# Graph convolutions: rows split into f16 parts tile by tile, with a scale from a bound

## The diff under test

Each layer's scale is computed from a bound on its rows. For the first layer the bound is 16 times the largest column sum of the absolute weights; for a later one it is taken from the largest high part of the layer before, that layer's largest absolute bias and the next weights' largest column sum. The high part is written by ScalarE out of PSUM, tile by tile, with the degree and the scale in one factor; the low part by VectorE out of PSUM, tile by tile. Both exist twice, for alternating layers. The last tile's turn and multiply stand inside the first sums of the next layer. GpSimd adds the identity to the counts' own block, which replaces the own row in `base`; the bias is added at the finish, and the last layer adds the residual in an operation of its own. `vector_scale` keeps its bit operations, and makes `there` and `back` as the degrees times the scale and its inverse.

```diff
...
+        if between is not None:
+            between(e)
         for t in range(T):
             e.tensor_scalar(self.dst[:, t, :], self.src[:, t, :], self.mv[:, t, 0:1], self.rs[:, t, 1:2],
...
+        self.hi, self.lo = ([k.sb(ctx, [P, T, D], f16) for _ in range(min(2, n))] for _ in range(2))
...
+    def gpsimd(self, e):
+
+        if self.loops:
+            e.tensor_copy(self.id16[:, :], self.k.ident[0:P, 0:P]).then_inc(*self.id_set.by())
+            e.wait_ge(*self.id_set.at(1))
+            for v in range(self.layers * T):
+                own = self.ads[v % self.RING][:, (v % T) * P:(v % T) * P + P]
+                e.wait_ge(*self.ad_in[v % self.RING].at(32 * (v // self.RING + 1)))
+                e.tensor_tensor(own, own, self.id16[:, :], ALU.add).then_inc(*self.looped.by())
+
+    def size(self, n):
+        return self.k.PS[:, (6, 7, 0)[n], 0:D]
+
+    def tensor_sizes(self, e):
+        for n in range(self.layers):
+            e.wait_ge(*self.sized.at(n + 1))
+            for h in range(2):
+                m = e.matmul(self.size(n), self.k.ones[:, :], self.sizes[n][:, h, :], start=h == 0, stop=h == 1)
+            m.then_inc(*self.size_full.by())
...
         if u >= 2:
-            e.wait_ge(*self.hs_out.at(u - 1))
+            e.wait_ge(*self.rest.at(u - 1))
...
     def tensor_sums(self, e, v, js):
         n, t = v // T, v % T
         if js[0] == 0:
-            e.wait_ge(*self.ad_in[v % self.RING].at(32 * (v // self.RING + 1)))
+            if self.loops:
+                e.wait_ge(*self.looped.at(v + 1))
+            else:
+                e.wait_ge(*self.ad_in[v % self.RING].at(32 * (v // self.RING + 1)))
             if v >= 2:
                 e.wait_ge(*self.finished.at(v - 1))
         for j in js:
-            if t == 0 and j % 5 == 0:
-                e.wait_ge(*self.rest.at(5 * n + j // 5 + 1))
-            for x, part in enumerate((self.hi, self.lo)):
+            if t == 0:
+                e.wait_ge(*self.rest.at(n * T + j + 1))
+            for x, part in enumerate((self.hi[n % 2], self.lo[n % 2])):
...
     def tensor(self, e):
+        self.tensor_sizes(e)
         for t in range(T):
             self.tensor_turn(e, t)
             if t > 0:
                 self.tensor_multiply(e, t - 1)
         self.tensor_multiply(e, T - 1)
-        self.tensor_top(e, 0)
         for n in range(self.layers):
             more = n + 1 < self.layers
             for t in range(T):
-                u = (n + 1) * T + t - 1
-                self.tensor_sums(e, n * T + t, range(0, 13))
-                if more and t > 0:
+                v, u = n * T + t, (n + 1) * T + t - 1
+                if t == 0 and n == 0:
+                    self.tensor_sums(e, v, range(0, T))
+                elif t == 0:
+                    self.tensor_sums(e, v, range(0, 11))
+                    self.tensor_turn(e, n * T + T - 1)
+                    self.tensor_sums(e, v, range(11, 17))
+                    self.tensor_multiply(e, n * T + T - 1)
+                    self.tensor_sums(e, v, range(17, T))
+                elif not more:
+                    self.tensor_sums(e, v, range(0, T))
+                else:
+                    if t == 1:
+                        self.tensor_sums(e, v, range(0, 4))
+                        self.tensor_top_spread(e, n)
+                        self.tensor_sums(e, v, range(4, 13))
+                    else:
+                        self.tensor_sums(e, v, range(0, 13))
                     self.tensor_turn(e, u)
-                self.tensor_sums(e, n * T + t, range(13, T))
-                if more and t > 0:
+                    self.tensor_sums(e, v, range(13, T))
                     self.tensor_multiply(e, u)
-            if more:
-                self.tensor_turn(e, (n + 1) * T + T - 1)
-                self.tensor_multiply(e, (n + 1) * T + T - 1)
-                self.tensor_top(e, n + 1)
+                if more and t == 0:
+                    self.tensor_top_turn(e, n)
+
+    def scalar_sizes(self, e):
+        for n in range(self.layers):
+            e.wait_ge(*self.w_in[n].at(16))
+            e.activation(self.sizes[n][:, :, :], self.w[n][:, :, :], ACT.Abs).then_inc(*self.sized.by())
...
     def scalar_rows(self, e, u):
-        t = u % T
+        n, t = u // T, u % T
         e.wait_ge(*self.multiplied.at(u + 1))
-        if u >= T:
-            e.wait_ge(*self.topped.at(u - T + 1))
-            if self.loops:
-                e.wait_ge(*self.based.at(u - T + 1))
-        e.activation(self.HS[:, t, :], self.k.PS[0:P, 4 + u % 2, 0:D], ACT.Copy,
-                     scale=self.dis[:, t:t + 1]).then_inc(*self.hs_out.by())
+        if t == 0:
+            e.wait_ge(*self.scale_made.at(2 * n + 1))
+        e.activation(self.hi[n % 2][:, t, :], self.k.PS[0:P, 4 + u % 2, 0:D], ACT.Copy,
+                     scale=self.there[n % 2][:, t:t + 1]).then_inc(*self.hi_out.by())
...
-            e.wait_ge(*self.scale_made.at(n + 1))
-            for t0 in range(0, T, 5):
-                e.activation(self.hi[:, t0:t0 + 5, :], self.HS[:, t0:t0 + 5, :], ACT.Copy,
-                             scale=self.sc[:, 0:1]).then_inc(*self.halved.by())
...
     def vector_rows(self, e, u):
 
         n, t = u // T, u % T
-        e.wait_ge(*self.hs_out.at(u + 1))
-        e.tensor_reduce(self.tops[:, t:t + 1], self.HS[:, t, :], AX.X, ALU.max,
-                        apply_absolute_value=True).then_inc(*self.topped.by())
-        if self.loops:
-            if t == 0:
-                e.wait_ge(*self.bias_in[n].at(16))
-            if u >= T:
-                e.wait_ge(*self.finished.at(u - T + 1))
-            b = e.scalar_tensor_tensor(self.base[:, t, :], self.HS[:, t, :], self.dis[:, t:t + 1], self.bias[n][:, :],
-                                       ALU.mult, ALU.add)
-            b.then_inc(*self.based.by())
-            if n == self.layers - 1:
-                e.wait_ge(*self.based.now())
-                e.tensor_tensor(self.base[:, t, :], self.base[:, t, :], self.k.X[:, t, :],
-                                ALU.add).then_inc(*self.vs.by())
-
...
+        e.scalar_tensor_tensor(self.lo[n % 2][:, t, :], self.k.PS[0:P, 4 + u % 2, 0:D], self.there[n % 2][:, t:t + 1],
+                               self.hi[n % 2][:, t, :], ALU.mult, ALU.subtract).then_inc(*self.rest.by())
+        if n + 1 < self.layers:
+            e.tensor_reduce(self.tops[:, t:t + 1], self.hi[n % 2][:, t, :], AX.X, ALU.max,
+                            apply_absolute_value=True).then_inc(*self.topped.by())
+
+    def vector_sizes(self, e):
+
+        for n in range(self.layers):
+            e.wait_ge(*self.size_full.at(n + 1))
+            e.tensor_reduce(self.most[:, n:n + 1], self.size(n), AX.X, ALU.max).then_inc(*self.size_made.by())
+        for n in range(self.layers - 1):
+            e.wait_ge(*self.bias_in[n].at(16))
+            e.tensor_reduce(self.shift[:, n:n + 1], self.bias[n][:, :], AX.X, ALU.max,
+                            apply_absolute_value=True).then_inc(*self.size_made.by())
+        e.wait_ge(*self.size_made.at(1))
+        e.tensor_scalar(self.big[:, :], self.most[0:P, 0:1], 16.0, 2.0 ** -90, ALU.mult, ALU.max).then_inc(*self.vs.by())
+        self.vector_scale(e, 0)
+
+    def vector_top(self, e, n):
         e.wait_ge(*self.topped.at((n + 1) * T))
         e.tensor_reduce(self.top[:, :], self.tops[:, :], AX.X, ALU.max).then_inc(*self.top_made.by())
         e.wait_ge(*self.top_turned.at(n + 1))
-        e.tensor_reduce(self.one[:, :], k.PS[0:1, 6, 0:P], AX.X, ALU.max).then_inc(*self.top_made.by())
-        e.wait_ge(*self.top_spread.at(n + 1))
-        e.tensor_scalar(self.big[:, :], k.PS[0:P, 7, 0:1], 2.0 ** -90, None, ALU.max).then_inc(*vs.by())
+        e.tensor_reduce(self.one[:, :], self.k.PS[0:1, 6, 0:P], AX.X, ALU.max).then_inc(*self.top_made.by())
+
+    def vector_bound(self, e, n):
+
+        e.wait_ge(*self.top_spread.at(n))
+        e.wait_ge(*self.size_made.at(2 * self.layers - 1))
+        e.scalar_tensor_tensor(self.big[:, :], self.k.PS[0:P, 7, 0:1], self.sc[:, n - 1, 1:2], self.shift[:, n - 1:n],
+                               ALU.mult, ALU.add).then_inc(*self.vs.by())
+        e.wait_ge(*self.vs.now())
+        e.tensor_scalar(self.big[:, :], self.big[:, :], self.most[0:P, n:n + 1], 2.0 ** -90, ALU.mult,
+                        ALU.max).then_inc(*self.vs.by())
+        self.vector_scale(e, n)
+
...
-        e.wait_ge(*self.scale_made.at(n + 1))
-        for x, t0 in enumerate(range(0, T, 5)):
-            e.wait_ge(*self.halved.at(5 * n + x + 1))
-            e.scalar_tensor_tensor(self.lo[:, t0:t0 + 5, :], self.HS[:, t0:t0 + 5, :], sc[:, 0:1],
-                                   self.hi[:, t0:t0 + 5, :], ALU.mult, ALU.subtract).then_inc(*self.rest.by())
...
+        out = x if not self.loops else self.Y[v % 3][:, :]
+        m = e.scalar_tensor_tensor(out, self.k.PS[0:P, v % 2, 0:D], self.back[n % 2][:, t:t + 1],
```

(116 more changed lines are left out.)

## The program it belongs to

```python
def gcn_layer(h, src, dst, norm, n, W, b):
    h = h @ W
    msg = h[src] * norm[:, None]
    return jax.ops.segment_sum(msg, dst, num_segments=n) + b
...
# _L2_gnn_ref: src and dst have every node appended as its own neighbour (self loops)
disq = jnp.where(deg > 0, deg ** (-0.5), 0.0)
norm = disq[src] * disq[dst]
h = jax.nn.relu(gcn_layer(x, src, dst, norm, n, W1, b1))
h = jax.nn.relu(gcn_layer(h, src, dst, norm, n, W2, b2))
h = gcn_layer(h, src, dst, norm, n, W3, b3)
...
# _L3_gnn_ref: h = x @ W, norm from its own degrees, no loops, no bias
x = x + _L2_gnn_ref(_layernorm(x, axis=-1), edge_index, batch0, L2_gnn_W1, L2_gnn_b1, ...)
x = x + _L2_ffn_ref(...)[0]
x = x + _L3_gnn_ref(_layernorm(x, axis=-1), L3_gnn_W, edge_index)
x = x + _L3_ffn_ref(...)[0]
```

## Baseline

| what | before |
|---|---|
| time, median of 3 | 4345.15 us (4342.9 to 4345.42) |
| profiled execution, its span | 4349.89 us, 4348.3 us |
| TensorE, VectorE, ScalarE, GpSimd busy | 80%, 63%, 38%, 29% |
| the sums' matmuls (L2265), both convolutions | 5000 in 572.9 us busy |
| from the first normalised row of the three-layer convolution to its first finished sum | 2805.91 to 2850.23 us |
| the same in the one-layer convolution: first normalised row, first matmul of the sums | 3856.58, 3892.60 us |

### Its profile

One profiled execution on the slowest core, in us unless ns is written; L12 is line 12 of the kernel. 1 busy time (PEld: TensorE's weight loads), 2 busy tenths in 40 slices (PEclk: granted clock), 3 DMA queues, 4 the chain that ended last, 5 costly groups with the idle time before them and its releaser, 6 DMA issues. The chain is left out here.

```text
span 4348.3 us, 66741 instructions
## 1 busy us (share of the span) xinstructions
PE 3493.6 (80%) x23636; PEld 3068.2 (71%) x23636; DVE 2720.6 (63%) x6897; ACT 1641.1 (38%) x4268; POOL 1262.5 (29%) x1272
## 2 busy tenths in 40 slices
PE   4687774854777885998889999799997799959795
PEld 3565564643665665785888888699997799949695
DVE  6899996564888848874788888832234433363544
ACT  1344543212444444562666666621111233320131
POOL 6777761726777710000000000000000222200263
PEclk8778787976887887999999999899999899979897
DMA  5455543244555554510000000233444211153425
GB/s 157 134 156 149 145 138 108 97 108 122 144 159 145 158 154 119 127 26 15 1 1 1 1 1 1 64 101 109 123 121 164 99 37 37 33 137 108 145 72 127
DMA packets 196537, 418.06 MB, mean 96 GB/s; under 512 B 54821, under 2 KB 127659, under 8 KB 195840
## 3 DMA queue, kind: packets, MB, share of 16 engines
q1 hardware_dynamic: 135296, 250.07, 20.4%
q0 software_dynamic: 60928, 164.04, 13.4%
HBM read 329.61 MB, written 84.35 MB: 95 GB/s over the span
## 5 line engine op out<-in xcount | busy, mean ns | idle before, releaser
L820 POOL DMA_INDIRECT sb<-features,sb x850 | 836.9, 985 | 262.1 <-issue 258.2
L1966 PE MATMUL ps<-sb 128*128 128x125 f32 x5184 | 635.6, 279 | 71.2 <-DVE sb L2030 70.1
L1966 PEld LDWEIGHTS ps<-sb 128*128 128x128 f32 x5184 | 595.0, 192 | 111.7 <-DVE sb L2030 110.5
L2265 PE MATMUL ps<-sb 125*125 125x256 f16 x5000 | 572.9, 276 | 15.8 <-DVE sb L2365 15.8
L2265 PEld LDWEIGHTS ps<-sb 125*125 125x125 f16 x5000 | 560.4, 138 | 21.0 <-issue 16.0
L2644 POOL MEMSET sb<- 128x240 f32 x3 | 0.9, 301 | 1560.7 <-POOLq L105 1488.8
L2998 ACT ACTIVATE sb<-ps,sb 128x128 f32<-128x128 f32 x784 | 221.0, 376 | 547.8 <-PE ps L2924 547.8
L1997 ACT ACTIVATE sb<-ps 128x125 f32<-128x125 f32 x1296 | 330.7, 273 | 223.2 <-PE ps L1966 194.6
L1117 PE MATMUL ps<-sb 128*125 128x260 f32 x1700 | 385.6, 386 | 7.1 <-PEq L1115 6.8
L2924 PE MATMUL ps<-sb 128*128 128x128 f32 x3136 | 383.2, 277 | 1.8 <-DVE sb L2965 1.8
L1117 PEld LDWEIGHTS ps<-sb 128*125 128x125 f32 x1700 | 318.5, 189 | 87.7 <-issue 36.2
(11 more groups left out here) (327 smaller groups left out, 5206.6 us busy)
## 6 DMA issues: line engine op xcount, KB each, us to landing
sb<-adj SPq DMA_DIRECT2D x125, 683.6 KB
neg<-sb SPq DMA_DIRECT2D x25, 683.6 KB
adj<-sb SPq DMA_DIRECT2D x25, 683.6 KB
sb<-neg SPq DMA_DIRECT2D x25, 683.6 KB
sb<-rows_y SPq DMA_DIRECT2D x30, 560.0 KB
sb<-in_L_ffn_W SPq DMA_DIRECT2D x16, 1024.0 KB
sb<-features,sb POOLq DMA_INDIRECT x850
sb<-adj SPq DMA_DIRECT2D x125, 79.3 KB
```

The source lines that it names most:

```text
L820: e.indirect_dma_start(hgs[i % 4][:, w, :], None, k.HR, indirect(ids[i % 3][:, w:w + 1])).then_inc(*hg_in[i % 4].by(16))
L1966: return e.matmul(sums(n, g)[:, 0, :], V[:, y, (4, 0, 5, 1, 2, 3)[g], :], self.old_h(n)[:, y, :], start=False, stop=y == 1, skip_group_che ...
L2265: m = e.matmul(self.k.PS[0:P, v % 2, 0:D], self.ads[v % self.RING][:, j * P:j * P + P], part[:, j, :], start=j == 0 and x == 0, stop=j == ...
```

## Measured

The kernel needs nearly the same time, 0.33% less.

| | before | after |
|---|---|---|
| time, median of 8 runs | 4345.28 us (4342.9 to 4348.85) | 4331.68 us (4326.54 to 4334.85) |
| ratio of after to before, 95% interval | | 0.9967 [0.9956, 0.9978] |
| the profiled execution, its span | 4349.89, 4348.3 us | 4334.85, 4333.1 us |

The changed kernel is 13.6 us faster by the medians. The interval of the ratio is 9.6 to 19.1 us. The forecast was 25 us, and the median lies 1.7 us above the range.

A forecast was written before the change was run, and what follows sets the result against it. The prediction took the convolutions as bound by TensorE during sums and by one serial chain at each layer's beginning; 22.6 - 0.6 + 1 + 2.5 - 0.5 = 25 us gained, so 4320 us, range 4312 to 4330 us.

The forecast's parts named there:

- the range: Whole kernel: 4312 to 4330 us around the forecast of 4320 us; faster by over 0.2% was given 0.93.
- The boundaries: Both inner boundaries of the three-layer convolution: the serial chain goes, 11.3 us each, 22.6 us for two.
- the wait for the maximum: At the layer boundaries: about 0.6 us comes back where TensorE waits for the last tile's maximum.
- should shrink to a steady tile: Each inner layer boundary: the step between finishes falls from 17.83 us to 6.54 us.
- the halves of five tiles: Layer boundary before the change: halves made five tiles each also pace the next layer's first sums.
- The start of the three-layer convolution: Stage start to first finish: first finish near 2849 us against 2850.23, a gain of 1 us.
- at 1.08 us a tile the multiplies end near 2843: Three-layer start: multiplies behind the third's wait, near 2818, run at 1.08 us a tile and end near 2843 us.
- The start of the one-layer convolution: One-layer convolution: it has one bound, not three, so an estimated gain of 2.5 us.
- The wait at the start: Convolution start: the third multiply waits for a remainder VectorE makes only behind the last normalised row, near 2818 us.
- GpSimd's additions: Between loads and sums: should hide under the eight-deep ring; if slower than a tile's sums, kernel ends near 4395 us.
- The 0.5 us for the last layer's separate residual add: End of the last layer: its separate residual add costs 0.5 us.
- The sum: Whole kernel: 22.6 - 0.6 + 1 + 2.5 - 0.5 = 25 us gained, so 4320 us.

## Afterwards

### Why the prediction was wrong in size and right in direction

The kernel became faster because the work between two layers of the three-layer convolution left the path: the maximum over all rows, the scale, and halves made five tiles at a time. With it went TensorE's idle time there. Before, TensorE waited 3.96 us ahead of the sums at the first boundary and then ran at a granted clock of 0.52 for 6 us; after the change it was busy through the whole step, at 1.00. The steps over the two inner boundaries went from 17.83 and 18.19 us to 7.75 and 7.51 us, 20.8 us in all, and that is the main cause. With the last tile's turn and multiply put back in front of the next sums, and the rest of the change kept, the steps were 9.74 and 9.53 us. With GpSimd's self loops alone in the kernel before, they stayed at 16.18 and 17.10 us and the time at a ratio of 0.9998. Put in one after another, the self loops bring 2.7 of the 20.8 us, the early scale with the split by tiles 14.0, and the last tile's place inside the sums 4.0.

- **The boundaries** were forecast at 22.0 us, once the wait for the maximum was taken off, and gave 20.8, or 20.1 with the two tiles that carry the spreading of the maximum. The mechanism was right. The step that was mis-sized is "should shrink to a steady tile": the boundary's tile holds two multiplies, that of the last tile but one, which ran behind the finish, and that of the last. 7.51 us, not 6.54. At the first boundary VectorE also reduces the maximum just ahead of the finish, which makes it 7.75 us. And the halves of five tiles, which the prediction said pace the first sums too, didn't: in the trace of before the sums' matmuls behind the 3.96 us wait follow each other without a gap, and what slows them is the lower clock.
- **The start of the three-layer convolution** was forecast as a gain of 1 us and lost 2.5. This is the step that failed. The wait itself was seen: the third multiply was expected near 2818 us in the time of before, 21.8 us after the stage's start, and came 22.0 us after it; bound and scale, estimated at 3 us, took 3.18. What failed is "at 1.08 us a tile the multiplies end near 2843": from the third multiply to the first finish 31 us were forecast, and it took 34.48. Behind 3.76 us without work TensorE's granted clock was 0.55 for 6 us. The Trainium skill's page "TensorE: Matmul & The Clock Gate" (Part 1) says that an idle array's clock is gated to 1.2 GHz and that activity brings back 2.4; the trace agrees, with 0.55 behind the wait and 1.00 afterwards. With 13 matmuls in the wait whose product nobody reads, and nothing else altered, the clock stayed at 1.00 and that stretch took 31.96 us; in a third trace with the same code up to there, where the clock was 0.79, it took 33.24. So the lower clock cost the changed kernel 2.5 us. The rest is the pace: a tile takes 1.14 us at full clock too (multiplies at 2830.61 and 2832.89 us, two tiles apart) instead of 1.08, about 1.2 us over some 20 tiles. That the multiply now waits for the low part and not for the high one is a likely reason for it, but it was not tried by itself.
- **The start of the one-layer convolution** was forecast as a gain of 2.5 us and gave 1.1. With 8 such matmuls in the wait it gave 2.8: the same omitted clock.
- **The wait at the start** was taken as the price of the new order: the third multiply stands behind all 25 normalised rows. It isn't needed. With the low parts made right beside the normalised rows, the two starts shortened by 4.6 and 5.3 us and the kernel took 4317.78 us.
- **GpSimd's additions** were expected to hide, and did: 75 of them at 0.40 us in the median, and the sums' matmuls have no idle time in front of them. The 0.5 us for the last layer's separate residual add aren't seen: VectorE's add takes 0.42 us, but the next stage's first copy comes 4.14 us after the last finish, where it came 4.22 us after it.
- **The sum**: 25 us were forecast, 18.8 stand in the two convolutions; the 6.2 us between are 3.5 at the three-layer start, 1.4 at the one-layer start and 1.8 at the boundaries, less the 0.5 that the add didn't cost. The first timing gave 13.6, a second one of the same kernel 18.7 at a ratio of 0.9957 [0.9945, 0.9969]. The 5 us between the two timings are put down to spread, by argument and not by a run: the first convolution began between 2791.4 and 2802.0 us in eight traces whose code up to there is the same, and in the two traces of the changed kernel at 2801.48 and 2793.17. 18.8 us off the 4345.28 us of before would be 4326.5 us, inside the range. So it took both to miss the range, a sum too high by 6 us and a spread that the range left too little room for; which way the spread went was chance, as far as the runs show.

### What to carry to other kernels

When a step's input comes later than it did, count the wait and then what the wait does to TensorE's clock: 3.8 us without work cost 2.5 us more behind it, and some matmuls that nobody reads, put into the wait, gave them back. In another trace 3.3 us without work cost 1.3. The same holds for a wait that a change removes: the old layer boundary held both costs, too. A buffer that an engine now frees behind another engine's long queue (here 25 normalised rows) is best freed in between: cut the queue into tiles. A gain of 0.4% is read from stretches of the trace that the change touches, since the rest of this program alone spreads over some 10 us.

### What the runs showed of the hardware beyond that

The steps between finishes repeat to 0.01 us from trace to trace (6.53 to 6.55 us a tile in every one), while the start of the first convolution, behind stages full of indirect transfers, moved by 10.6 us between eight traces of the same code up to there. And how soon the clock falls behind a short wait, and how long it stays low, differs from trace to trace: in the one-layer convolution of the changed kernel the first group of multiplies behind 2.42 us without work took 1.10 us, the next ones 1.84 and 1.74; in a second trace of the same kernel, behind 2.58 us, they took 1.52, 1.91 and 1.08.
